# Attention scores laid out as columns in the opening of a four-layer graph network, with four constant fills moved

## The chip, the cores and the metric

The kernel runs on one core of a Trainium2 chip. The metric is the device time of one execution in microseconds (us), as the median of several executions. Five engines run their own instruction lists and meet through semaphores: TensorE (PE; its weight loads are shown apart, as PEld), VectorE (DVE), ScalarE (ACT), GpSimd (POOL) and SyncE (SP), which here issues the DMAs.

## The reference

x is 4096x128, adj is 4096x4096. Four graph layers follow each other, each with a residual and a layer norm. The part that matters is the start of the first one:

```
feat_1 = x @ a[:F];  feat_2 = x @ a[F:]          # one number per node each
e = leaky_relu(feat_1 + feat_2.T, 0.2)
U = softmax(where(adj > 0, e, -9e15), axis=1)
feat = f(x, 0.5*U @ x, rowsum(U*P), coe) ...     # then U @ feat, and three more layers
```

The kernel writes the softmax as products of exponentials of feat_1 and feat_2 with a mask for the sign of their sum, so all that the first layer needs of the scores is feat_1 and feat_2: once as columns (node = partition, 32 tiles of 128 nodes, tile `f12[128, 32, 2]`), and once as rows in DRAM (`scratch_f1` and `scratch_f2`, 4096 numbers each), from which feat_1 is read back, broadcast over the partitions, for every fourth row tile.

## The kernel before

The opening (the first 48 us) loads x in four parts and turns it: for g in 0..7, PE turns four tiles of x (128x128 f32) into one PSUM bank (L1185), ACT copies the bank to `xT` (L1382; `xT` is the tile `feat` in the trace), and PE computes the scores of the group before (L1178): the two columns `acol` are the weights and 512 columns of `xT` stream through, which gives two rows of 512 scores in a bank of its own. ACT copies these two rows to `f2row` (L1379, inside the same loop, after the copies of two groups later) and counts s_fc. SP waits for all eight (L1067) and writes both rows to DRAM (L1068, L1069).

After the loop PE multiplies `a2rep` with the first two groups of `xT` (L1193), which gives feat_1 broadcast, for ACT to copy to `f1g` (L1389). Then it turns the rows of `f2row` back into columns, 32 turns of 2x128 to 128x2 (L1198), and sums the squares of two weight matrices (L1202, which wants the DVE's products of L1526 and L1527, semaphore p_w). Then its main step begins with the turned blocks of adj (L1219).

DVE has the maxima of x (L1518, L1519), the squares (L1526, L1527), then waits for the columns of scores (L1528, s_f 9), copies them to `f12` (L1529), reduces them (L1530 to L1532, s_red) and waits for the sums of squares (L1534, s_f 10). POOL takes the maximum over the partitions (L1334). From L1535 on DVE runs a chain in which each instruction waits for the one before: scalar factors (L1537 to L1549, s_ex), one product of weights (L1552), comparisons of `f1g` with the negated feat_2 (L1507, 32 of them for the first group of row tiles), the columns of factors in `y1` and `y2` (L1576, L1577, and two constant columns each, L1578 and L1579), the first mask (L1619) and then the low halves of `y1` and `y2` (L1586). ACT computes sigmoid and exponentials of two small tiles (L1392 to L1394), waits for s_ex, computes the exponentials of the scores (L1397 to L1400), copies the first turned block of adj (L1430) and fills the high halves of `y1` and `y2` (L1411).

After that, row tiles of adj are worked through in stages: a (the first product of U), b, c and d, with a selective scan behind. Their loops are the same in both kernels.

Of the kernel before, what the change touches and what calls it, by code (L numbers as in the profile page):

```python
# [19 lines left out]
ACT = mybir.ActivationFunctionType  # L20
# [5 lines left out]
P = 128  # L26
N = 4096
D = 128
NT = N // P
BANK = 512  # L30
COLS = D + 3
# [54 lines left out]
def build(nc, A, out):  # L86
    ctx = ExitStack()
    with ctx:
# [7 lines left out]
        y1 = sb("y1", [P, NT, 2 * COLS], F16)  # L96
        y2 = sb("y2", [P, NT, 2 * COLS], F16)
        y1b = sb("y1b", [P, NT, 2 * D], F16)
        y2b = sb("y2b", [P, NT, 2 * D], F16)
        f2row = sb("f2row", [P, N + 4], F32)  # L100
# [5 lines left out]
        idf = sb("idf", [P, P], F32)  # L106
        idb = sb("idb", [P, P], BF16)
        ones = sb("ones", [P, P], F32)
        acol = sb("acol", [P, 2], F32)
# [17 lines left out]
        f12 = sb("f12", [P, NT, 2], F32)  # L127
# [81 lines left out]
        PS = ctx.enter_context(nc.psum_tensor("PS", [P, 8, BANK], F32))  # L209
# [3 lines left out]
        f1d = nc.dram_tensor("scratch_f1", [1, N], F32).ap()  # L213
        f2d = nc.dram_tensor("scratch_f2", [1, N], F32).ap()
# [3 lines left out]
        xT = feat[:, :, :].rearrange("p t d -> p (t d)")  # L218
# [819 lines left out]
        def _(q):  # L1038
# [25 lines left out]
                n_w += 1  # L1064

            q.dma_start(adjt[:, 1, :], adj_rows[1]).then_inc(S["adj1"], 16)
            q.wait_ge(S["s_fc"], 8)  # L1067
            q.dma_start(f1d, f2row[0:1, 0:N]).then_inc(S["s_f1d"], 16)  # L1068
            q.dma_start(f2d, f2row[1:2, 0:N]).then_inc(S["s_f2d"], 16)  # L1069

            def group(g):
                q.dma_start(f1g[:, g % 2, :], f1d[0, g * BANK:(g + 1) * BANK].partition_broadcast(P)).then_inc(S[f"f1_{g % 2}"], 16)
# [93 lines left out]
        def _(p):  # L1166
# [4 lines left out]
            def scores(b):  # L1171

                p.wait_ge(S["s_xT"], b + 1)
                if b == 0:
                    p.wait_ge(S["s_a"], 18)
                if b >= 4:
                    p.wait_ge(S["s_fc"], b - 3)
                p.matmul(PS[0:2, 4 + b % 4, :], acol[:], xT[:, b * BANK:(b + 1) * BANK], start=True, stop=True).then_inc(S["s_f"], 1)  # L1178
            for g in range(8):
                if g % 2 == 0:  # L1180
                    p.wait_ge(S[f"s_x{g // 2}"], 16)
                if g >= 3:
                    p.wait_ge(S["s_xT"], g - 2)
                for k in range(4):
                    ins = p.transpose(PS[:, g % 3, k * P:(k + 1) * P], xs[:, 4 * g + k, :], idf[:])  # L1185
                ins.then_inc(S["s_tr0"], 1)
                if g >= 1:
                    scores(g - 1)
            scores(7)

            p.wait_ge(S["s_a"], 19)
            for g in range(2):
                p.matmul(PS[:, 1 + g, :], a2rep[:], xT[:, g * BANK:(g + 1) * BANK], start=True, stop=True).then_inc(S["s_tr0"], 1)  # L1193
            for b in range(8):
                p.wait_ge(S["s_fc"], b + 1)
                for k in range(4):
                    t = 4 * b + k
                    ins = p.transpose(PS[:, 0, 2 * t:2 * t + 2], f2row[0:2, t * P:(t + 1) * P], idf[0:2, 0:2])  # L1198
            ins.then_inc(S["s_f"], 1)

            p.wait_ge(S["p_w"], 1)
            p.matmul(PS[:, 3, 0:2 * D], ones[:], tb[:, 0:2 * D], start=True, stop=True).then_inc(S["s_f"], 1)  # L1202


            def step(it, par, static):
# [166 lines left out]
        def _(s):  # L1372
            ch = Chain(s, S["a_chain"])
            s.wait_ge(S["s_a"], 17)
            s.activation(acol[:], PS[:, 3, BANK - 2:BANK], ACT.Copy).then_inc(S["s_a"], 1)

            def scores(b):
                s.wait_ge(S["s_f"], b + 1)
                s.activation(f2row[0:2, b * BANK:(b + 1) * BANK], PS[0:2, 4 + b % 4, :], ACT.Copy).then_inc(S["s_fc"], 1)  # L1379
            for g in range(8):  # L1380
                s.wait_ge(S["s_tr0"], g + 1)
                s.activation(xT[:, g * BANK:(g + 1) * BANK], PS[:, g % 3, :], ACT.Copy).then_inc(S["s_xT"], 1)  # L1382
                if g >= 2:
                    scores(g - 2)
            scores(6)
            scores(7)
            for g in range(2):
                s.wait_ge(S["s_tr0"], 9 + g)
                s.activation(f1g[:, g, :], PS[:, 1 + g, :], ACT.Copy).then_inc(S[f"f1_{g}"], 16)  # L1389
# [2 lines left out]
            ch(s.activation(coe[:], coe[:], ACT.Sigmoid))  # L1392
            ch(s.activation(Aneg[:], Aneg[:], ACT.Exp))
            ch(s.activation(Aneg[:], Aneg[:], ACT.Copy, scale=-1.0))  # L1394
            s.wait_ge(S["s_ex"], 1)

            s.activation(EE[:, 0, :], f12[:, :, 1], ACT.Exp, bias=sc[:, 0:1])  # L1397
# [104 lines left out]
        def _(v):  # L1502
            ch = Chain(v, S["v_chain"])
# [21 lines left out]
            v.wait_ge(S["s_w1"], 32)  # L1525
            ch(v.tensor_tensor(tb[:, 0:D], W1[:], W1[:], ALU.mult))  # L1526
            v.tensor_tensor(tb[:, D:2 * D], Wg[:], Wg[:], ALU.mult).then_inc(S["p_w"], 1)  # L1527
            v.wait_ge(S["s_f"], 9)  # L1528
            ch(v.tensor_copy(f12[:, :, :].rearrange("p t k -> p (t k)"), PS[:, 0, 0:2 * NT]))  # L1529
            ch(v.tensor_reduce(red[:, 0:1], f12[:, :, 1], AX_X, ALU.max))  # L1530
            ch(v.tensor_reduce(red[:, 1:2], f12[:, :, 1], AX_X, ALU.min))
            v.tensor_scalar(red[:, 1:2], red[:, 1:2], -1.0, None, ALU.mult).then_inc(S["s_red"], 1)  # L1532
            ch(v.tensor_scalar(nf2[:], f12[:, :, 1], -1.0, None, ALU.mult))
            v.wait_ge(S["s_f"], 10)  # L1534
            ch(v.tensor_reduce(sc[:, 6:8], PS[:, 3, 0:2 * D].rearrange("p (k d) -> p k d", k=2), AX_X, ALU.max))  # L1535
            v.wait_ge(S["s_red"], 2)
            ch(v.tensor_scalar(sc[:, 0:1], stat[:, 0:1], -1.0, None, ALU.mult))  # L1537
# [36 lines left out]
            for y, k in ((y1, 0), (y2, 1)):  # L1574
                for c, E in ((D, EE), (D + 1, EE2)):
                    ch(v.tensor_scalar(y[:, :, c], E[:, k, :], SUMSCALE, None, ALU.mult))  # L1576
                    ch(v.scalar_tensor_tensor(out=y[:, :, COLS + c], in0=E[:, k, :], scalar=SUMSCALE, in1=y[:, :, c], op0=ALU.mult, op1=ALU.subtract))  # L1577
                ch(v.memset(y[:, :, D + 2], 1.0))  # L1578
                ch(v.memset(y[:, :, COLS + D + 2], 0.0))  # L1579
            ch.end(); ch.close()  # L1580

            def firstlow(k, y):
# [295 lines left out]
```

## Time and profile before

| | us |
|---|---|
| median of 3 executions | 1439.96 |
| lowest and highest | 1439.92, 1440.4 |
| profiled execution, its own time | 1439.93 |
| its span in the profile | 1437.3 |
| PE busy | 1234.8 (86%) |
| DVE busy | 1210.2 (84%) |
| ACT busy | 593.5 (41%) |

The profiled execution is 2.6 us longer than its span; what lies outside belongs to the start and the end. The busy times say little about this change, which lies in the opening alone: it is read from the waits and the timeline of that stretch.

### The profile page before, as it was taken

What the parts mean: (1) busy time and instruction counts of PE and PEld (TensorE: products, weight loads), DVE (VectorE), ACT (ScalarE), POOL (GpSimd) and SP (SyncE); (2) the same over time, 40 slices, a digit from 0 to 9 for tenths busy, and PEclk for the clock granted to TensorE, in tenths of its full rate; (3) what the DMA queues carried; (4) which work ended last, traced back from release to release, by engine and by line L of the source; (5) the groups of instructions that cost most, each with busy time, mean ns of one, the idle gap of its engine ahead of it and who ended that gap; (6) DMA issues with size and microseconds to landing.
All of it is one profiled execution on the core that took longest, in us unless ns stands there. A gap on an engine that the chain in (4) does not pass through costs nothing. (4 is left out here: it accounts for less than half of the span.)

```text
span 1437.3 us, 27487 instructions
## 1 busy us (share of the span) xinstructions
PE 1234.8 (86%) x8473; PEld 873.4 (61%) x8473; DVE 1210.2 (84%) x2343; ACT 593.5 (41%) x953; POOL 507.4 (35%) x273
## 2 busy tenths in 40 slices
PE   6399989999799999989998986789779787977664
PEld 3288878888588888878886765533334243323222
DVE  6989979996888888867776664799999999999996
ACT  6645544554011111122221336346637735663432
POOL 0000000000562222211210000188867867886882
PEclk9699999999899999999999999999999999999898
DMA  8389998997578888768777755388968877896982
GB/s 270 110 284 357 351 349 289 355 346 275 207 268 296 291 293 293 272 215 262 261 264 268 245 179 183 109 279 282 310 218 285 298 253 259 281 307 221 300 299 76
DMA packets 99870, 379.59 MB, mean 264 GB/s; under 512 B 11852, under 2 KB 24918, under 8 KB 91606
## 3 DMA queue, kind: packets, MB, share of 16 engines
q1 hardware_dynamic: 95624, 376.72, 76.4%
q10 hardware_dynamic: 4176, 2.10, 0.5%
q8 instruction: 25, 0.41, 0.1%
q14 instruction: 45, 0.37, 0.1%
HBM read 342.56 MB, written 36.21 MB: 264 GB/s over the span
## 5 line engine op out<-in xcount | busy, mean ns | idle before, releaser
L632 POOL TENSOR_TENSOR s2T<-feat,adjt 128x1024 f32<-128x1024 f32 x128 | 386.7, 3022 | 273.4 <-DVE room L1734 174.7
L676 DVE TENSOR_TENSOR_SCAN y<-PS,state,s2T 128x1024 f32<-128x1024 f32 x128 | 299.6, 2341 | 8.6 <-ACT PS L554 8.1
L461 PE MATMUL PS<-mT,idf 128*128 128x512 f32 x350 | 171.4, 619 | 56.4 <-DVE mT L669 56.4
L554 ACT ACTIVATE PS<-y2b,Aneg 128x1024 f32<-128x1024 f32 (+1 forms) x128 | 141.8, 1115 | 157.7 <-DVE y L676 156.4
L1445 ACT ACTIVATE rstd<-mv,sc 128x1 f32<-128x1 f32 x96 | 28.3, 295 | 320.3 <-DVE mv L1729 320.3
L461 PEld LDWEIGHTS PS<-mT,idf 128*128 128x128 f32 x350 | 63.4, 193 | 159.7 <-DVE mT L669 97.6
L1233 PE MATMUL PS<-y,s1T 128*128 128x262 f16 x1024 | 135.8, 281 | 28.3 <-DVE y L1586 18.4
L1723 DVE SCALAR_TENSOR_TENSOR adjt<-adjt 128x1024 f32<-128x1024 f32 (+1 forms) x86 | 145.2, 1688 | 13.8 <-DVE room L1734 10.3
L1430 ACT ACTIVATE mT<-PS 128x1024 fp8e4<-128x1024 bf16 x128 | 124.3, 1024 | 23.0 <-PE PS L1219 22.6
L1339 POOL TENSOR_TENSOR feat<-feat,k 128x1024 f32<-128x1024 f32 x4 | 7.7, 1918 | 349.0 <-DVEq L1715 349.0
L1242 PE MATMUL PS<-y,s2T 128*128 128x262 f16 x1024 | 122.7, 276 | 5.1 <-DVE y L1586 5.1
L1233 PEld LDWEIGHTS PS<-y,s1T 128*128 128x128 fp8e4 x1024 | 98.2, 100 | 43.8 <-issue 28.9
L1261 PE MATMUL PS<-y1b,s1T 128*128 128x256 f16 x1024 | 119.3, 275 | 4.1 <-DVE y2b L1677 4.1
L1268 PE MATMUL PS<-y2b,s2T 128*128 128x256 f16 x1024 | 119.1, 275 | 2.2 <-DVE s2T L1695 2.2
L1310 PE MATMUL PS<-y,s1T 128*128 128x256 f16 x1024 | 120.7, 278 | 0.0
L669 DVE TENSOR_TENSOR mT<-y,adjt 128x1024 f32<-128x1024 f32 x87 | 111.9, 1286 | 3.4 <-PE PS L461 3.4
L1242 PEld LDWEIGHTS PS<-y,s2T 128*128 128x128 fp8e4 x1024 | 99.9, 98 | 22.8 <-DVE y L1586 6.2
L1261 PEld LDWEIGHTS PS<-y1b,s1T 128*128 128x128 fp8e4 x1024 | 100.6, 99 | 16.8 <-DVE y2b L1677 4.4
L1310 PEld LDWEIGHTS PS<-y,s1T 128*128 128x128 fp8e4 x1024 | 102.4, 100 | 13.8 <-issue 0.6
L461 PE MATMUL PS<-room,idf 128*128 128x512 f32 x160 | 82.5, 640 | 32.7 <-DVE room L669 32.7
L1268 PEld LDWEIGHTS PS<-y2b,s2T 128*128 128x128 fp8e4 x1024 | 101.1, 99 | 15.2 <-issue 2.9
L1310 PE MATMUL PS<-y,mT 128*128 128x256 f16 x912 | 108.2, 278 | 2.2 <-DVE y L1775 2.2
(243 smaller groups left out, 1839.9 us busy)
## 6 DMA issues: line engine op xcount, KB each, us to landing
adjt<-scratch_bc SPq DMA_DIRECT2D x256, 512.0 KB, 4.7
adjt<-in_adj_dram SPq DMA_DIRECT2D x32, 2048.0 KB, 10.5
adjt<-in_adj_dram SPq DMA_DIRECT2D x34, 1024.0 KB, 5.2
mT<-scratch_mT SPq DMA_DIRECT2D x64, 512.0 KB, 4.5
adjt<-in_adj_dram SPq DMA_DIRECT2D x54, 512.0 KB, 4.8
scratch_mT<-mT SPq DMA_DIRECT2D x32, 512.0 KB, 10.7
scratch_s1T<-s1T SPq DMA_DIRECT2D x32, 512.0 KB, 9.1
s1T<-scratch_s1T SPq DMA_DIRECT2D x32, 512.0 KB, 3.7
```

The lines of the kernel that those rows point to most:

```text
L461: ins = p.matmul(PS[:, sums_at(h) + b, :], idf[:], hC[i % NHC][:, b * BANK:(b + 1) * BANK], start=False, stop=(n == DS - 1))
L554: s.activation(decay(i), half(dt4, a, h), ACT.Exp, scale=Aneg[:, h, n:n + 1]).then_inc(S["m_dA"], 1)
L632: g.tensor_tensor(dBu[:, i % 2, :], half(dtu4, a, h), BC[:, i % NB, 0, :], ALU.mult).then_inc(S["m_dBu"], 1)
L669: v.tensor_tensor(hC[n % NHC], hh[:, i % 4, :], BC[:, i % NB, 1, :], ALU.mult).then_inc(S["m_hC"], 1)
L676: v.tensor_tensor_scan(hh[:, i % 4, :], decay(i), dBu[:, i % 2, :], state[:, i:i + 1], ALU.mult, ALU.add).then_inc(S["m_h"], 1)
L1233: p.matmul(PS[:, 2 * op, 0:2 * COLS], s1T[:, op, j * P:(j + 1) * P], y1[:, j, :], start=(j == 0), stop=(j == NT - 1))
L1242: ins = p.matmul(PS[:, 2 * op + 1, 0:2 * COLS], s2T[:, op, j * P:(j + 1) * P], y2[:, j, :], start=(j == 0), stop=(j == NT - 1))
L1261: p.matmul(PS[:, 2 * par, 0:2 * D], s1T[:, par, j * P:(j + 1) * P], y1b[:, j, :], start=(j == 0), stop=(j == NT - 1))
L1268: ins = p.matmul(PS[:, 2 * par + 1, 0:2 * D], s2T[:, par, j * P:(j + 1) * P], y2b[:, j, :], start=(j == 0), stop=(j == NT - 1))
L1310: ins = p.matmul(PS[:, par % 2, 0:2 * D], masks4[par][:, j * P:(j + 1) * P], y[:, j, 0:2 * D], start=(j == 0), stop=(j == NT - 1))
L1430: s.activation(mT[:, par, g * 1024:(g + 1) * 1024], PS[:, 4 + g, :].bitcast(BF16), ACT.Copy, saturate=False).then_inc(S["a_adjE"], 1)
L1723: v.scalar_tensor_tensor(out=a, in0=a, scalar=0.0, in1=a, op0=ALU.is_gt, op1=ALU.not_equal, accum_out=cnt[:, "bcd".index(st), bass.ds(it, ...
```

## The change

- Scores: for each of the 32 tiles of 128 nodes PE loads the tile of `xT` as weights and streams the two columns `acol` through it. The result is the columns of scores, and they all lie in one bank, PS[:, 4]. The copies to `f2row` in the loop of ACT are gone, as are the 32 turns after the loop.
- DVE waits for the eight groups (s_f 8) and copies the columns from PS[:, 4]; its wait for the sums of squares is s_f 9.
- Rows: after the sums of squares PE waits for s_red 1 and turns `f12[:, :, k]` (128x32) into 32 rows of 128, for k = 0 and 1; ACT copies 32x256 to `f2row` behind its three small activations, after a wait for s_f 10; SP waits for that one copy and writes each row of scores from 32 partitions.
- Fills: the four constant columns of `y1` and `y2` are written right after L1527, ahead of the wait for the scores.

```diff
-            q.wait_ge(S["s_fc"], 8)
-            q.dma_start(f1d, f2row[0:1, 0:N]).then_inc(S["s_f1d"], 16)
-            q.dma_start(f2d, f2row[1:2, 0:N]).then_inc(S["s_f2d"], 16)
+            q.wait_ge(S["s_fc"], 1)
+            q.dma_start(f1d.rearrange("o (t p) -> (o t) p", p=P), f2row[0:NT, 0:P]).then_inc(S["s_f1d"], 16)
+            q.dma_start(f2d.rearrange("o (t p) -> (o t) p", p=P), f2row[0:NT, P:2 * P]).then_inc(S["s_f2d"], 16)
...
-                if b >= 4:
-                    p.wait_ge(S["s_fc"], b - 3)
-                p.matmul(PS[0:2, 4 + b % 4, :], acol[:], xT[:, b * BANK:(b + 1) * BANK], start=True, stop=True).then_inc(S["s_f"], 1)
+                for t in range(4 * b, 4 * b + 4):
+                    ins = p.matmul(PS[:, 4, 2 * t:2 * t + 2], xT[:, t * P:(t + 1) * P], acol[:], start=True, stop=True)
+                ins.then_inc(S["s_f"], 1)
...
-            for b in range(8):
-                p.wait_ge(S["s_fc"], b + 1)
-                for k in range(4):
-                    t = 4 * b + k
-                    ins = p.transpose(PS[:, 0, 2 * t:2 * t + 2], f2row[0:2, t * P:(t + 1) * P], idf[0:2, 0:2])
-            ins.then_inc(S["s_f"], 1)
-
             p.wait_ge(S["p_w"], 1)
             p.matmul(PS[:, 3, 0:2 * D], ones[:], tb[:, 0:2 * D], start=True, stop=True).then_inc(S["s_f"], 1)
+
+            p.wait_ge(S["s_red"], 1)
+            for k in range(2):
+                ins = p.transpose(PS[0:NT, 0, k * P:(k + 1) * P], f12[:, :, k], idf[:])
+            ins.then_inc(S["s_f"], 1)
...
-            def scores(b):
-                s.wait_ge(S["s_f"], b + 1)
-                s.activation(f2row[0:2, b * BANK:(b + 1) * BANK], PS[0:2, 4 + b % 4, :], ACT.Copy).then_inc(S["s_fc"], 1)
...
+            s.wait_ge(S["s_f"], 10)
+            s.activation(f2row[0:NT, 0:2 * P], PS[0:NT, 0, 0:2 * P], ACT.Copy).then_inc(S["s_fc"], 1)
             s.wait_ge(S["s_ex"], 1)
...
-            v.wait_ge(S["s_f"], 9)
-            ch(v.tensor_copy(f12[:, :, :].rearrange("p t k -> p (t k)"), PS[:, 0, 0:2 * NT]))
+            for y in (y1, y2):
+                ch(v.memset(y[:, :, D + 2], 1.0))
+                ch(v.memset(y[:, :, COLS + D + 2], 0.0))
+            v.wait_ge(S["s_f"], 8)
+            ch(v.tensor_copy(f12[:, :, :].rearrange("p t k -> p (t k)"), PS[:, 4, 0:2 * NT]))
...
-            v.wait_ge(S["s_f"], 10)
+            v.wait_ge(S["s_f"], 9)
...
-                ch(v.memset(y[:, :, D + 2], 1.0))
-                ch(v.memset(y[:, :, COLS + D + 2], 0.0))
```

## Rows read from the trace of the kernel before

**Rows 1.** Waits, 0 to 60 us: who waited for whom, total us, times, longest

```profile
DVE f L1529 <- PE PS L1198: 7.5, 1, 7.5
```

**Rows 2.** Timeline, 0 to 40 us: start us, us, engine, line, op, out<-in

```profile
19.02 1.98 PE L1193 MATMUL PS<-feat,a2rep 128*128 128x512 f32 x4
...
20.93 2.17 PE L1198 MATMUL PS<-idf,f2row 2*128 2x2 f32 x32
...
23.04 0.70 PE L1202 MATMUL PS<-tails,ones 128*128 128x256 f32 x2
23.14 0.23 DVE L1529 COPY f<-PS 128x64 f32<-128x64 f32 x1 [7.53 <-PE PS L1198]
...
24.12 0.42 DVE L1535 TENSOR_REDUCE sc<-PS 128x2 f32<-128x256 f32 x1
```

**Rows 3.** Waits of DVE, 24 to 80 us: the only one for another engine

```profile
DVE s1T L1619 <- ACT mT L1430: 0.4, 1, 0.4
```

**Rows 4.** Timeline: the fills and the instruction behind them; the square before the wait

```profile
15.32 0.29 DVE L1527 TENSOR_TENSOR tails<-Wg 128x128 f32<-128x128 f32 x1
...
47.41 0.09 DVE L1579 MEMSET y<- 128x32 f16 x1 [0.18 <-DVE y L1578]
47.53 1.23 DVE L1619 TENSOR_TENSOR s1T<-mT,s1r 128x1024 int32<-128x1024 int32 x1
```

**Rows 5.** Timeline: the loop of turns (L1185) and scores (L1178) on PE

```profile
5.24 1.97 PE L1185 MATMUL PS<-idf,xs 128*128 128x128 f32 x8 [2.80 <-DMA xs<-in_x_dram]
7.14 1.87 PE L1178 MATMUL PS<-feat,acol 128*2 128x512 f32 x2
...
10.48 0.66 PE L1185 MATMUL PS<-idf,xs 128*128 128x128 f32 x4
11.06 1.02 PE L1178 MATMUL PS<-feat,acol 128*2 128x512 f32 x2
12.01 0.66 PE L1185 MATMUL PS<-idf,xs 128*128 128x128 f32 x4
```

**Rows 6.** Timeline and source view: weight loads of 128x128 f32 beside short matmuls

```profile
1061.46 1.75 PEld L473 LDWEIGHTS PS<-wout,s1T 128*128 128x128 f32 x15 [0.24 <-issue]
927.41 0.50 PEld L1321 LDWEIGHTS PS<-red,ones 128*128 128x128 f32 x2 [0.74 <-ACT f2row L1489]
L1321 PEld LDWEIGHTS PS<-red,ones x2: 288/313/338, 927.4 to 927.6; 128*128 128x128 f32 x2
```

**Rows 7.** Source views: duration ns min/median/max, first and last start us

```profile
L1178 PE MATMUL PS<-feat,acol x16: 591/592/1057, 7.1 to 18.5; 128*2 128x512 f32 x16
L454 PE MATMUL PS<-y1b,tails x4: 1061/1061/1201, 927.9 to 930.6; 128*128 128x512 f32 x4
```

**Rows 8.** Stretches: length, PE, PEld, DVE, ACT, POOL busy, granted clock, DMA share, GB/s

```profile
29.50:32.90 3.40, 1.86 (x16) 1.55 (x16) 3.30 (x12) 3.35 (x4) 0.00 (x0) 0.50 0.95 400
619.90:623.30 3.40, 1.46 (x9) 1.09 (x10) 2.30 (x7) 1.40 (x5) 0.00 (x0) 1.00 0.00 0
623.40:626.80 3.40, 1.40 (x8) 0.74 (x6) 2.60 (x9) 0.92 (x3) 0.37 (x1) 0.50 0.58 181
879.30:882.70 3.40, 1.38 (x13) 1.26 (x14) 2.27 (x10) 1.50 (x4) 0.00 (x0) 1.00 0.22 88
882.80:886.20 3.40, 3.40 (x34) 3.06 (x32) 0.83 (x4) 2.86 (x3) 0.00 (x0) 1.00 0.03 4
```

**Rows 9.** Timeline: matmuls within the second and the fourth of these stretches

```profile
620.29 0.46 PE L1293 MATMUL PS<-W,room 128*128 128x128 f32 x2
881.49 1.47 PE L1310 MATMUL PS<-y,s1T 128*128 128x256 f16 x12
```

**Rows 10.** Timeline, 20 to 80 us: what ACT, DVE and PE do behind the new waits

```profile
26.98 0.32 ACT L1397 ACTIVATE EE<-f,sc 128x32 f32<-128x32 f32 x1 [1.97 <-DVE sc L1549]
...
31.98 0.25 DVE L1557 TENSOR_SCALAR Es<-EE,sc 128x64 f32<-128x64 f32 x1
...
68.30 1.91 PE L1219 MATMUL PS<-idb,adjt 128*128 128x128 bf16 x16
```

More of the change, by code:

```diff
@@ L1382, in _ @@
                 s.activation(xT[:, g * BANK:(g + 1) * BANK], PS[:, g % 3, :], ACT.Copy).then_inc(S["s_xT"], 1)
[L1383 to L1386, printed above, removed]
             for g in range(2):
```

## The prediction, made before the changed kernel was run

> **What bounds the kernel now.** The change touches only the opening, so I read that stretch, not the busy shares. I began with the waits of the first 60 us [rows 1]: DVE stands 7.5 us for the 32 small turns of PE (L1198), its longest wait there. The timeline [rows 2] shows the order on PE: L1193 at 19.02, L1198 from 20.93 to 23.10, L1202 from 23.04 to 23.74. DVE copies the columns at 23.14, and reduces the sums of squares at 24.12 (L1535). Then I asked for all waits of DVE from 24 to 80 us [rows 3]: 0.4 us for another engine, the rest its own chain. So from 24.12 to about 79 us DVE is the path, and a shift of L1535 is a shift of everything behind it. Every later stage follows in a chain of semaphores and there is no work against a fixed clock time, so I carry the shift to the end one for one. The sum is made against the profiled execution, 1439.93 us (span 1437.3 and 2.6 around it), 0.03 below the median of 1439.96.
>
> **The fills.** A fill takes 0.09 us behind a wait of 0.18 for the instruction before it, and the next instruction follows 0.12 after its start [rows 4]. A pair costs 0.27 + 0.27 + 0.03 = 0.57 us, and there are two pairs: 1.14 us off DVE's path. In their new place they run from 15.61 (end of L1527 [rows 4]) to about 16.75, ahead of the wait that ends at 23.14 [rows 2]. The cover is that wait; it is gone only if the scores were there before 16.75, and no case below reaches that. Gain: 1.14 us.
>
> **The scores, price of one.** Today a group costs 0.58 us for four turns (10.48 to 11.06) and 0.95 us for the scores (11.06 to 12.01) [rows 5]. The new group has four f32 matmuls, and the profile counts each f32 matmul as two instructions with a weight load each (L1178 is x2 for one matmul [rows 5]). So eight loads of 128x128 f32, each with two columns streaming. What a load costs at this rate the trace shows twice. At L473 15 loads take 1.75 us with 0.19 for the last, so 0.111 us from one to the next, beside matmuls of 128 columns [rows 6]. That is an upper bound at full clock, since the 128 columns may set it; the lower bound is the small turns of L1198, 0.065 us each (2.17 us by 32, less the tail [rows 2]). At L1321, the only place with an f32 load of this size and four columns, two loads with durations of 288 and 338 ns lie in 0.50 us [rows 6], 0.16 to 0.21 us from start to start, and the matmuls right behind it (L454) last 1061 ns [rows 7], against the 592 of L1178 with the same 512 columns. That is the lower clock level, 1.2 GHz. I take 0.11 us at 2.4 GHz and 0.22 at 1.2 (double, as the durations and the streaming double), with 0.065 to 0.12 and 0.16 to 0.235 as ends. The Trainium skill (TensorE: Matmul & The Clock Gate, section LDWEIGHTS (loading the stationary operand)) gives a load about its columns over 1.2 in ns, whatever the rows, and names no clock level beside it. That would be 107 ns at either level; L473 agrees, L1321 and the small turns don't. By it alone the result is rival 4.
>
> **Which clock.** This decides the sign. At the start PE runs at 1.2 GHz: the first pass of the scores lasts 1057 ns as at L454, both last 1.87 us together, and most later passes 592 [rows 5, 7]. So the clock rose after eight turns and a full matmul of 512 columns, without a gap between them. The new kernel takes those streaming matmuls away and leaves turns, and loads with two columns. What PE did before the clock fell or failed to rise elsewhere stands in five stretches [rows 8]. From 29.5 to 32.9 PE made sixteen turns in a row (1.86 us busy) and stayed at 0.50. Ahead of 623.3 it was busy 1.46 us with nine matmuls, among them short f32 ones like L1293 [rows 9], with 1.09 us of weight loads, and the granted clock fell from 1.00 to 0.50. Ahead of 882.7 it was busy less, 1.38 us, but with twelve matmuls of 256 columns in one run [rows 9], and the clock stayed at 1.00. So short matmuls and loads, which the profile calls busy, did not hold the clock where a run of long ones did. The new loop is turns and short ones only, which is the first two cases and not the third. I expect 1.2 GHz through the whole score loop.
>
> **The sum at 1.2 GHz.** A group of turns costs 0.95 us (1.90 for eight, 5.24 to 7.14 [rows 5]). From 7.14: eight groups of scores at 8 x 0.22 = 1.76 make 14.1 us, six more groups of turns 5.7, end at 26.9. L1193 has four passes in 1.91 us now (19.02 to 20.93 [rows 2]); less some 0.2 for the switch and doubled it is 3.4, to 30.3. L1202 doubles to about 1.2: 31.5. DVE's L1529 to L1533 fit in between (1.0 us from 23.14 to 24.12 [rows 2]), so what is late is the sums of squares: in the old kernel they were ready while DVE reduced, in the new one DVE waits for L1202, which stands behind L1193 in PE's order. L1535 moves from 24.12 to 31.55, +7.4 us; less 1.14 for the fills: +6.3 us. That is 1439.96 + 6.3 = **1446.3 us**. With the ends of the load price (64 loads): 0.16 gives 3.9 less, 1442.4; 0.235 gives 1.0 more, 1447.3.
>
> **The rest of the change, at no cost.** The 32 turns of L1198 (2.1 us of PE) are gone; that is in the sum, since L1202 follows L1193. ACT loses eight copies in the loop; no one waits for ACT there once they are gone, as PE needs 1.5 us or more for a group and ACT one copy. PE's new wait for s_red stands ahead of two turns and of L1219; DVE gives s_red within 1.0 us of its copy (23.14 to 24.12 [rows 2]), near 28, long before L1202 is done, so it costs nothing. ACT's new wait and copy stand ahead of the exponentials L1397. Now ACT is ready for them 1.97 us before 26.98 [rows 10], at 25.0, which is 4.1 after L1193's end on PE (20.93 [rows 2]). In the new kernel that is 30.3 + 4.1 = 34.4, and with about 0.5 for the copy L1397 starts at 34.9, +7.9, where DVE moved +7.4. DVE asks for them at L1557, 31.98 [rows 10], over 4 us after they are ready, so 0.5 more is covered, as is the fill of y1 behind it. On SP the writes of the rows move to about 35, and behind them the load of adj tile 2 to about 40; even with 10 us to land it is there by 50, and PE turns that tile only at 68.3 [rows 10], later in the new kernel. Writing from 32 partitions instead of one is as small a transfer and changes nothing there.
>
> **Rivals.**
> 1. *Full clock.* If short matmuls hold the clock as well as long ones, it rises near 9 us as now. Then a group of scores costs 0.89 instead of 0.95; over seven groups 0.4 us less; L1193 starts at 18.6, L1202 ends at 18.6 + 1.91 + 0.70 = 21.2, L1535 starts at 21.25 instead of 24.12. 2.9 + 1.14 = 4.0 us gained: 1435.9 (1433.2 with loads of 0.065, 1436.4 with 0.12). For it: the profile calls PE busy without a gap in such work, and the clock held through L1198, whose 32 short turns stood beside the long L1193. Against it: the five stretches [rows 8]. It ends on the other side; what decides is whether the clock rises before 12 us and stays.
> 2. *Half of each.* The clock rises somewhere within the loop, or one of the long L1193 passes brings it up: each group at full clock saves about 1.3 us, so 2 to 4 us off the first sum, 1440.5 to 1444; I put it at 1443.
> 3. *It doesn't shorten DVE's wait, at any clock.* Weight load and matmul don't overlap for such small ones: 0.22 us each at 2.4 GHz. Seven groups cost 0.8 us more each, 5.7 in all; L1535 at about 27.3, +3.2 - 1.14 = +2.1: 1442. L473 speaks against it.
> 4. *The loads don't slow with the clock.* 0.11 us each also at 1.2 GHz, turns and L1193 slow all the same: 64 x 0.11 = 7.0 less than the forecast, 1439.3. L1321's 0.16 to 0.21 speaks against it.
>
> **How the numbers follow.** The forecast (1.2 GHz throughout) has 0.56, with a range of its own from 1442.4 to 1448.5 (the load price, and 1 to 2 us for where later rises and falls of the clock meet the shifted stages). Rival 1 has 0.29, rival 2 0.08, rival 3 0.03, rival 4 0.04. The range that holds 8 in 10 must reach rival 1: 1435.4 to 1448.2. A measurement of this kernel can tell about 0.2%, 2.9 us, from no change. Faster by more: 0.25 (most of rival 1). Within: 0.10 (the rest of it, rival 4 and the low parts of 2 and 3). Slower: 0.65.
>
> **What would show it.** L1178 in the new profile: 64 loads, about 0.22 us apart throughout and a granted clock of 0.50 beside them (or groups of turns that keep taking 0.95 us). If they are 0.11 apart from 9 us on, rival 1 holds. DVE's wait ahead of L1529 grows to about 10 us from 7.5 less the fills, and a second wait appears at L1535 for L1202, 3 to 4 us (under 2 at full clock). L1619 should start at 47.53 + 6.3 = 53.8. ACT's wait at L1397 should vanish. The prediction is wrong if the loads don't double with the clock, if the clock rises in spite of the short matmuls, or if stage a absorbs the shift.

## The result and the profile after

The changed kernel takes 1447.52 us (median of five, 1444.04 to 1449.3), beside 1440.4 for the kernel before. The ratio is 1.0044, with a 95% interval of 1.0027 to 1.006: slower, by 0.3% to 0.6%. The profiled execution took 1449.3 us, with a span of 1446.6.

First the loop of turns (L1185) and scores (L1177) on PE, in the timeline of the kernel after: start us, duration us, engine, line, what it writes and reads. It answers [rows 5].

```profile
5.34 1.97 PE L1185 MATMUL PS<-idf,xs 128*128 128x128 f32 x8 [2.89 <-DMA xs<-in_x_dram]
7.14 1.87 PE L1177 MATMUL PS<-acol,feat 128*128 128x2 f32 x8
...
9.55 1.83 PEld L1177 LDWEIGHTS PS<-acol,feat 128*128 128x128 f32 x8
...
12.00 1.83 PEld L1177 LDWEIGHTS PS<-acol,feat 128*128 128x128 f32 x8
...
22.02 3.41 PE L1177 MATMUL PS<-acol,feat 128*128 128x2 f32 x16
25.30 3.76 PE L1193 MATMUL PS<-feat,a2rep 128*128 128x512 f32 x4
```

From the loads of one group to those of the next it is 2.45 us (9.55 to 12.00), where the old kernel took 1.53. Eight loads last 1.83 with 0.33 for the last, so 0.21 us from one to the next, and this pace holds to the end of the loop at 25.2. The source view gives the durations, ns min/median/max, then first and last start:

```profile
L1177 PEld LDWEIGHTS PS<-acol,feat x64: 287/333/337, 7.1 to 25.0; 128*128 128x128 f32 x64
L1185 PE MATMUL PS<-idf,xs x32: 421/421/477, 5.3 to 21.8; 128*128 128x128 f32 x32
```

A turn never takes less than 421 ns, where most turns of the kernel before take 273. These are 1.2 GHz numbers throughout. The column of the granted clock does not show it here, though the prediction named a 0.50 in it as its sign. For 13 to 25 us it reads 1.00 (length, PE, PEld, DVE, ACT, POOL busy, clock, DMA share, GB/s):

```profile
13.00:25.00 12.00, 12.00 (x60) 12.00 (x59) 2.88 (x12) 2.44 (x5) 0.00 (x0) 1.00 0.90 324
```

The first value other than 1.00 in this profile comes after 35 us. Ahead of the first change of clock that a profile holds, the column is no evidence here, and the durations have to be asked. The same row shows PE and its loads busy for all of the 12 us.

Then DVE, in the timeline, which answers [rows 2] and [rows 4]:

```profile
25.54 0.22 DVE L1525 COPY f<-PS 128x64 f32<-128x64 f32 x1 [8.89 <-PE PS L1177]
...
28.85 0.66 PE L1195 MATMUL PS<-tails,ones 128*128 128x256 f32 x2
...
29.62 0.42 DVE L1531 TENSOR_REDUCE sc<-PS 128x2 f32<-128x256 f32 x1 [3.13 <-PE PS L1195]
...
33.39 0.30 ACT L1390 ACTIVATE EE<-f,sc 128x32 f32<-128x32 f32 x1
...
51.91 1.23 DVE L1613 TENSOR_TENSOR s1T<-mT,s1r 128x1024 int32<-128x1024 int32 x1
```

The columns come 2.4 us later than before although 32 turns are gone, and DVE then waits 3.1 us more for the sums of squares: 5.5 us later at this point. The first mask starts at 51.91 instead of 47.53, 4.4 us later, since the fills are out of DVE's path. ACT starts its exponentials without a wait. The sums themselves took 0.66 us, no more than at full clock (0.70 before): the clock rose at the end of the matmuls of 512 columns ahead of them (L1193), not in the loop. In the second profile of the same kernel it rose a little later, the sums took 1.06 us and DVE reduced them at 29.99.

### The profile page after: what moved, and what is told of

The parts are those of the page before. It is cut to its first block and busy times, and to the rows that moved or that the text cites. A ratio compares the mean times of both kernels' runs of the same rounds, so it can differ in the third digit from the quotient of the medians.

```text
span 1446.6 us, 27513 instructions
## 1 busy us (share of the span) xinstructions
PE 1249.0 (86%) x8491; PEld 891.0 (62%) x8491; DVE 1209.2 (84%) x2343; ACT 589.8 (41%) x946; POOL 507.0 (35%) x273
## 5 line engine op out<-in xcount | busy, mean ns | idle before, releaser
L676 DVE TENSOR_TENSOR_SCAN y<-PS,state,s2T 128x1024 f32<-128x1024 f32 x128 | 299.5, 2341 | 9.9 <-ACT PS L554 9.5
L1308 PE MATMUL PS<-y,s1T 128*128 128x256 f16 x1024 | 126.2, 286 | 0.0
L1231 PEld LDWEIGHTS PS<-y,s1T 128*128 128x128 fp8e4 x1024 | 98.4, 100 | 43.3 <-issue 27.5
L1308 PEld LDWEIGHTS PS<-y,s1T 128*128 128x128 fp8e4 x1024 | 105.2, 103 | 16.5 <-issue 0.6
L1266 PEld LDWEIGHTS PS<-y2b,s2T 128*128 128x128 fp8e4 x1024 | 100.6, 98 | 13.5 <-issue 1.9
L1308 PE MATMUL PS<-y,mT 128*128 128x256 f16 x912 | 105.1, 274 | 2.3 <-DVE y L1769 2.2
```

Source lines behind the costliest of these rows:

```text
L676: v.tensor_tensor_scan(hh[:, i % 4, :], decay(i), dBu[:, i % 2, :], state[:, i:i + 1], ALU.mult, ALU.add).then_inc(S["m_h"], 1)
L1231: p.matmul(PS[:, 2 * op, 0:2 * COLS], s1T[:, op, j * P:(j + 1) * P], y1[:, j, :], start=(j == 0), stop=(j == NT - 1))
L1266: ins = p.matmul(PS[:, 2 * par + 1, 0:2 * D], s2T[:, par, j * P:(j + 1) * P], y2b[:, j, :], start=(j == 0), stop=(j == NT - 1))
L1308: ins = p.matmul(PS[:, par % 2, 0:2 * D], masks4[par][:, j * P:(j + 1) * P], y[:, j, 0:2 * D], start=(j == 0), stop=(j == NT - 1))
```

## The experiments

Each median stands beside that of the kernel before on the same chip (19 to 35 executions of it, 5 to 12 of the other). "First mask" is the start of DVE's first mask in the profiled execution (L1619 before), the point at which the opening hands over.

| kernel | first mask, us | median, us | before, us | ratio, 95% interval |
|---|---|---|---|---|
| before | 47.53 | | 1442.3 | |
| changed, again | 52.27 | 1447.93 | 1442.34 | 1.0041, 1.0028 to 1.0054 |
| fills only | 46.92 | 1441.47 | 1442.31 | 0.9995, 0.9983 to 1.0007 |
| delay of 4.4 us only | 51.59 | 1446.41 | 1442.31 | 1.003, 1.0018 to 1.0043 |
| changed, sums first | 49.12 | 1443.27 | 1442.31 | 1.0005, 0.9994 to 1.0015 |
| changed, warm start | 49.35 | 1444.02 | 1442.34 | 1.0017, 1.0003 to 1.0031 |
| changed, clock held | 45.21 | 1439.54 | 1442.31 | 0.9984, 0.9973 to 0.9994 |
| held, sums first | 43.27 | 1438.47 | 1442.34 | 0.9974, 0.9964 to 0.9984 |
| held by one, sums first | 41.63 | 1435.66 | 1442.34 | 0.9958, 0.9945 to 0.9971 |
| the same, again | 41.39 | 1437.02 | 1441.77 | 0.9963, 0.995 to 0.9976 |
| rows, fills, warm start | 45.62 | 1439.74 | 1441.77 | 0.9983, 0.9973 to 0.9993 |

**Is it the clock?** The changed kernel, with streaming work of no use added on PE:

```diff
+            for k in range(28):
+                p.matmul(PS[:, 7, 0:P], idb[:], idb[:], start=True, stop=True)
+            def stream(g):
+                for k in range(2):
+                    p.matmul(PS[:, 7, :].rearrange("p (k n) -> p k n", k=4), idb[:], idb[:].unsqueeze(1).broadcast_to([P, 4, P]), start=True, stop=True)
...
                 ins.then_inc(S["s_tr0"], 1)
+                stream(g)
                 if g >= 1:
                     scores(g - 1)
```

> The changed kernel with work of no use that keeps TensorE streaming: 28 matmuls of 128 bf16 columns before x arrives, and two of 512 columns in each group ahead of the scores. Theory (the loads are slow because the clock stays at 1.2 GHz): the loads of the scores lie 0.11 us apart instead of 0.21, a group takes 1.9 us instead of 2.46 in spite of its extra work, L1193 starts near 20.6 instead of 25.2, VectorE's L1531 near 23.2 instead of 29.6; 5 to 6 us below the changed kernel. Rival (a load before a matmul of two columns costs 0.21 us at any clock): a group takes 2.7 us, L1193 starts near 27 and the time is 2 us above the changed kernel.

Loads of the scores in the source view of that kernel, whose L1183 is L1177 of the changed one:

```profile
L1183 PEld LDWEIGHTS PS<-acol,feat x64: 190/192/192, 8.2 to 20.3; 128*128 128x128 f32 x64
```

And its timeline of PE, with the added matmuls (L1175) and the turns (L1191):

```profile
10.16 0.95 PE L1183 MATMUL PS<-acol,feat 128*128 128x2 f32 x8
10.97 0.64 PE L1191 MATMUL PS<-idf,xs 128*128 128x128 f32 x4
11.44 0.59 PE L1175 MATMUL PS<-idb 128*128 128x512 bf16 x2
11.87 0.95 PE L1183 MATMUL PS<-acol,feat 128*128 128x2 f32 x8
```

A load takes 190 to 192 ns instead of 333, and a group 1.71 us instead of 2.45 with two more matmuls in it. Its product behind the loop starts at 20.4 instead of 25.3. The first mask comes 6.7 to 7.1 us earlier than in the two profiles of the change, and the time falls by 8 us, 1447.9 to 1439.5, below the kernel before. The rival (a load of 0.21 us at any clock) is out: more work, less time. The column layout was slow because of PE's clock.

**Does short work fail to raise the clock, or to hold it too?** The same with the 28 matmuls ahead of x alone.

```diff
+            for k in range(28):
+                p.matmul(PS[:, 7, 0:P], idb[:], idb[:], start=True, stop=True)
+
             def scores(b):
```

> The changed kernel with the 28 matmuls ahead of x alone, and no streaming work in the loop. Theory (the short matmuls do not hold the clock): the clock is up when the first turns start, the first group or two go at full speed, then the loads are 0.21 us apart again and a group takes 2.46 us; L1193 starts at 23 to 24.5 instead of 25.2, and the time is 1 to 2 us under the changed kernel. Rival (only the rise fails for want of streaming; once up, the clock is held by short matmuls too): all groups at 1.3 us, L1193 starts near 16 to 17, the time is 8 us under the changed kernel.

Timeline of PE of that kernel (L1180 are the scores):

```profile
8.24 0.95 PE L1180 MATMUL PS<-acol,feat 128*128 128x2 f32 x8
9.80 1.71 PE L1180 MATMUL PS<-acol,feat 128*128 128x2 f32 x8
12.26 1.71 PE L1180 MATMUL PS<-acol,feat 128*128 128x2 f32 x8
```

And one stretch of it, in the columns used above:

```profile
9.50:23.00 13.50, 13.50 (x68) 13.50 (x66) 6.21 (x15) 2.98 (x5) 0.00 (x0) 0.50 0.94 319
```

Two groups ran at full speed, then eight matmuls that had taken 0.95 us took 1.71, and the rest of the loop went by at a granted clock of 0.50, with PE and its loads busy for every one of the 13.5 us. Here the change of clock is on record. Short matmuls behind weight loads neither raised nor held the clock. The first mask starts 2.6 us earlier than in the first profile of the change: DVE has the scores 2.4 earlier, at 23.14 instead of 25.54, of which 2.1 are the two groups and 0.3 the turns ahead of them. The median is 3.9 us under that of the changed kernel where 1 to 2 were expected; its twelve executions spread from 1436.7 to 1447.8, so I read no more into the difference.

**The wait for the sums.** L1195 moved ahead of L1193 in the changed kernel:

```diff
-            p.wait_ge(S["s_a"], 19)
-            for g in range(2):
-                p.matmul(PS[:, 1 + g, :], a2rep[:], xT[:, g * BANK:(g + 1) * BANK], start=True, stop=True).then_inc(S["s_tr0"], 1)
             p.wait_ge(S["p_w"], 1)
             p.matmul(PS[:, 3, 0:2 * D], ones[:], tb[:, 0:2 * D], start=True, stop=True).then_inc(S["s_f"], 1)
+            p.wait_ge(S["s_a"], 19)
+            for g in range(2):
+                p.matmul(PS[:, 1 + g, :], a2rep[:], xT[:, g * BANK:(g + 1) * BANK], start=True, stop=True).then_inc(S["s_tr0"], 1)
```

> The changed kernel with the sums of squares (L1195) ahead of L1193 on TensorE. Theory (3.1 us of the loss is VectorE waiting for the sums behind the broadcast product): VectorE's wait of 3.1 us at L1531 vanishes, but ScalarE's chain is 1.2 us later and holds the exponentials back, so the path gains 2 us: 1445.5. Rival (the wait is covered by something else that is as late): no change against the changed kernel, 1447.5.

DVE reduces the sums at 26.61 instead of 29.62 and has one wait left in the stretch. The waits of DVE, 15 to 60 us (the two others are the fills' own):

```profile
DVE f L1525 <- PE PS L1177: 8.9, 1, 8.9
```

The first mask starts 2.8 us earlier than in the first profile of the change and 3.15 earlier than in the second (49.12), nearly the whole wait. The median is 4.7 us under the changed kernel's, 1443.27 beside 1447.93. That is more than the opening gives, but the spread of single executions doesn't tell the two apart. I had expected 2, with ACT as the new late one: its exponentials started at 33.79, only 0.4 later than before the move and not 1.2, and DVE didn't wait for them.

**The fills.** The kernel before, with only the four fills moved as in the change:

```diff
+            for y in (y1, y2):
+                ch(v.memset(y[:, :, D + 2], 1.0))
+                ch(v.memset(y[:, :, COLS + D + 2], 0.0))
             v.wait_ge(S["s_f"], 9)
```

> The kernel before with the four fills alone moved ahead of the wait for the scores. Theory (fills are 1.14 us of VectorE's path, hidden in the new place): L1619 starts at about 46.4 us instead of 47.5, and the time is 1.1 us below before, 0.08%, less than a measurement can tell. Rival (the fills delayed nothing, or cost something in the new place): L1619 stays at 47.5.

The time was 0.8 us lower, too little to tell from nothing (0.9983 to 1.0007). In this profile the copy of the scores started at 23.60 instead of 23.14, for no reason in the edit, and the first mask came 23.32 us behind it, where it was 24.39 before: 1.07 us saved, as the 1.14 had it.

**What a late opening costs.** The kernel before with nothing of the change, and four reductions on DVE ahead of the wait for the sums:

```diff
+            for k in range(3):
+                v.tensor_reduce(rstd8[:, k:k + 1], xs[:, 8 * k:8 * k + 8, :].rearrange("p t d -> p (t d)"), AX_X, ALU.max)
+            v.tensor_reduce(rstd8[:, 3:4], xs[:, 24:29, :].rearrange("p t d -> p (t d)"), AX_X, ALU.max)
             v.wait_ge(S["s_f"], 10)
```

> The kernel before with four reductions of x, 4.4 us in all, put on VectorE ahead of its wait for the sums of squares; nothing of the change is in it. VectorE's path past the opening is then late by 4.4 us, as in the changed kernel. Theory A (the shift of the opening is carried one for one and the rest of the loss of the changed kernel is its own): 4.4 us over before, 0.31%. Theory B (a shifted start meets TensorE's falls to the low clock in other places and costs more): 6 to 9 us over before, with one or two more stretches of granted clock 0.50 than before, at the same places as in the changed kernel (near 80, 770 and 860 to 900 us).

The first mask was 4.06 us late and the median 4.1 us over before, with an interval of 2.6 to 6.2. One for one, theory A; of theory B's 6 to 9 us the interval reaches only the low edge. The profiles look like theory B. Source view of the scans (L676), first and last start us, in the kernels before, after and with the delay:

```profile
L676 DVE TENSOR_TENSOR_SCAN y<-PS,state,s2T x128: 2325/2343/2351, 929.9 to 1413.4; 128x1024 f32<-128x1024 f32 x128
```

```profile
L676 DVE TENSOR_TENSOR_SCAN y<-PS,state,s2T x128: 2324/2341/2350, 938.1 to 1422.7; 128x1024 f32<-128x1024 f32 x128
```

```profile
L676 DVE TENSOR_TENSOR_SCAN y<-PS,state,s2T x128: 2324/2341/2351, 935.7 to 1420.8; 128x1024 f32<-128x1024 f32 x128
```

After is 4.4 us late at the first mask, 8.2 at the first scan and 9.3 at the last; the delay alone goes 4.1, 5.8, 7.4. About 2.4 us of that can be the profiled execution of before, which with 1439.93 lay that far below the median of 1442.3 that 35 later executions gave (1436.8 to 1446.8). Part of theory B did come true: from 80 to 100 us the granted clock is 1.00 in the profile of before, 0.91 after and 0.90 with the delay alone. The lower clock from 740 to 800 us (0.91 instead of 0.94) and from 860 to 900 (0.87 instead of 0.91) says nothing on it, since the kernel with the fills alone, whose opening is early, has both too. How much of the excess is either, these profiles don't separate. Of the kernel after, the same question once more:

> The changed kernel once more, beside more executions of the kernel before, for the size of the loss. Theory A (the loss is the 4.4 us by which the opening is late, and what the first profile shows beyond it is where the two executions stood in their own spread): 4 to 5 us over before, 0.3%, and a profile whose VectorE is 4.4 us late at the first mask and between 3 and 10 us at the end. Theory B (the changed kernel loses 2 us or more in later stages as well): 6.5 us or more over before, 0.45%.

It gave 1447.93 and 5.6 us over before, with the opening 4.7 us late. The interval, 4.0 to 7.8 us, holds theory A and reaches theory B; whether the changed kernel loses another microsecond in the later stages stays open. The table as a whole speaks for one for one: in all ten rows the median lies over or under that of before by what the first mask is late or early, from 6.1 us early to 4.7 late, to within 1.4 us and in eight of them to within 0.8.

**A kernel that beats both.** The pieces together: the held clock and the sums first, then with one matmul a group instead of two.

```diff
             def stream(g):
-                for k in range(2):
+                for k in range(1):
                     p.matmul(PS[:, 7, :].rearrange("p (k n) -> p k n", k=4), idb[:], idb[:].unsqueeze(1).broadcast_to([P, 4, P]), start=True, stop=True)
```

> The held clock (28 matmuls first, two of 512 columns in each group) and the sums of squares ahead of L1193, together. Theory: VectorE's wait of 1.3 us for the sums goes, nothing else is late, the first mask starts at 43.9 us (47.5 before), 3.6 us under before: 1438.7 against 1442.3. Rival (ScalarE's chain is then the late one): the first mask stays at 45.2, as with the held clock alone, 1439.5.

> As the last one, with one matmul of 512 columns in each group instead of two. Theory if one is enough to hold the clock: a group takes 1.50 us instead of 1.71, the first mask starts at 42.4 and the time is 1.5 us lower still, 1437.2. If one is not enough: the clock falls within the loop, a group takes 2.7 us from there on, and the first mask starts near 50, 2 to 3 us over before.

Timeline of PE and DVE with one matmul a group (L1183 the scores, L1199 the sums):

```profile
11.87 0.95 PE L1183 MATMUL PS<-acol,feat 128*128 128x2 f32 x8
13.36 0.95 PE L1183 MATMUL PS<-acol,feat 128*128 128x2 f32 x8
...
18.30 0.23 DVE L1532 COPY f<-PS 128x64 f32<-128x64 f32 x1 [1.65 <-PE PS L1183]
...
19.28 0.42 DVE L1538 TENSOR_REDUCE sc<-PS 128x2 f32<-128x256 f32 x1
...
41.63 1.23 DVE L1620 TENSOR_TENSOR s1T<-mT,s1r 128x1024 int32<-128x1024 int32 x1
```

With two, the first mask came at 43.27, earlier than the 43.9 expected, and the time was 1438.47. With one the clock still held (a group is 1.49 us, 11.87 to 13.36), DVE waits only 1.65 us for the scores and not at all for the sums, and the first mask is at 41.63, 5.9 us before that of the kernel before. How much of this is the layout, and how much only the warm start? The kernel before with the fills moved and the 28 matmuls:

```diff
+            for k in range(28):
+                p.matmul(PS[:, 7, 0:P], idb[:], idb[:], start=True, stop=True)
+
             def scores(b):
```

> The kernel before (scores as rows) with the fills moved and the 28 matmuls ahead of x: what the old layout reaches at a held clock. Its own 512-column matmuls hold the clock. Theory: the clock is up when the turns start, 0.8 us off the first eight turns and 0.9 off the first scores, with the fills 2.5 to 3 us under before in the opening (first mask near 44.8), 1439.6. So the column layout with its clock held by one matmul a group (first mask at 41.6) is 3 us better than the row layout at full clock. Rival (the gain of the last runs is the warm start and not the layout): first mask near 42 here too, and 1436.

> The column layout with the warm start, one matmul of 512 columns a group and the sums first, again, on the same chip as the row layout with the warm start: 6 us under before, 3 us under the row layout, if the opening's 5.9 us (first mask 41.6 against 47.5) are carried one for one; less if part of the 6.7 us seen last time was luck.

The row layout with the same start has its first mask at 45.62 (0.8 later than expected) and takes 1439.74. On the same chip the column layout with its clock held takes 1437.02, 4.75 us under before and 2.7 under the rows; its two tests give 4.75 and 6.7 us, around the 5.9 of the opening (6.1 in the second profile).

These 2.7 us are not the layout alone, since the order on PE differs too. With its clock held but the sums still behind L1193, and two added matmuls a group, the column layout had its first mask at 45.21 and took 1439.54: about the same as the rows. And the rows have an order of their own to mend. In their kernel the broadcast product (L1196) still stands ahead of the turns that DVE waits for (L1201), though the last copy of scores that these turns want is done on ACT at 18.81 (start, duration, engine):

```profile
18.11 1.98 PE L1196 MATMUL PS<-feat,a2rep 128*128 128x512 f32 x4
18.22 0.59 ACT L1382 ACTIVATE f2row<-PS 2x512 f32<-2x512 f32 x1 [0.27 <-PE PS L1181]
20.02 2.17 PE L1201 MATMUL PS<-idf,f2row 2*128 2x2 f32 x32
22.30 0.23 DVE L1535 COPY f<-PS 128x64 f32<-128x64 f32 x1 [5.81 <-PE PS L1201]
```

Turns and sums moved ahead of that product would bring the scores up to 1.9 us earlier, by an estimate from these rows. This kernel was not run. Of the 4.0 to 4.2 us by which the opening of the column kernel is ahead of the rows, about half may thus be order. That the layout is worth something at full clock is likely; how much is not shown.

## Why the prediction was right, point by point

**The sign and the cause held.** The step that decided was the clock: the loop would lose the streaming matmuls that hold it, and go at 1.2 GHz. All 64 loads did, and with the clock held the same loads kept the price of full clock. The warm start added that the short work of this loop doesn't keep the clock up either, once it is up. The two stretches that I had compared [rows 8], one busier in which the clock fell and one less busy in which it stayed, pointed the right way, and busy time of short work told nothing.

**The price of a load** was 0.22 us and measured 0.21 at 1.2 GHz. At full clock the source is the kernel with the clock held:

```profile
8.23 1.08 PEld L1183 LDWEIGHTS PS<-acol,feat 128*128 128x128 f32 x8
18.51 1.97 PEld L1183 LDWEIGHTS PS<-acol,feat 128*128 128x128 f32 x16
```

Eight more loads cost 0.89 us, 0.111 each, exactly what L473 had said. (Eight loads of a group by themselves last longer than that, because the first of them starts early, under the matmul ahead of it.) The Trainium skill (TensorE: Matmul & The Clock Gate, section LDWEIGHTS (loading the stationary operand)) divides the columns by 1.2 to get a load's ns and has no clock in it, which makes 107 ns for 128 columns, by an estimate from that rule. In these runs the same load takes 0.111 or 0.21 us by the clock, so the rule fits the first only. Rival 4, the same price at either clock, is out.

**The turns** were mis-sized: I charged 0.95 us a group from the first eight, and 2.45 - 1.71 = 0.74 was measured, as the loads of the scores start 0.21 us ahead of their first matmul, under the last turns. Six groups make 1.3 us of it, and 64 loads at 0.214 instead of 0.22 another 0.4: the loop ended at 25.2 and not 26.9. The last 0.2 lie behind the loop, where the sum had 1.2 us for L1202 at the low clock and the clock was up again by then (0.66; in the second profile 1.06). So the sums were reduced at 29.62 instead of 31.55, and the opening lost 4.4 us where the sum had 6.3.

**The total came out near for a second reason.** 1446.3 was said and 1447.5 measured, but my sum started from 1439.96, the median of three executions at the low end of the spread. From 1442.3 the same sum would have given 1448.6; the opening's real 4.4 us gives 1446.7, with 1447.5 and 1447.9 measured. So an opening 1.9 us too long made up for a start 2.3 us too low, and that the total came so near is luck. The loss between the first two medians is 7.1 us with an interval of 3.9 to 8.6; the repeat beside 20 executions of before has 5.6, with 4.0 to 7.8, and the opening was 4.7 us late in it.

**The second wait** was foreseen, at L1531 for the sums: 3.1 us, where 3 to 4 were named, and 8.9 ahead of L1525 where about 10 were. **The fills** gave 1.07 for 1.14. **The moves at no cost** cost nothing: ACT has no wait at its exponentials any more (33.39, where 34.9 was said), and DVE none for them; SP's load of adj tile 2 is issued at 35.33, landed after 7.9 us, and no wait for it follows.

**The rivals.** Full clock (0.29, 1435.9) didn't happen in the change. With work added to hold the clock, and with the sums first, the layout takes 1435.7 to 1437.0, but that is another kernel than the one of the rival. Half of each (1443) is what the warm start alone gives, 1444.0. No overlap of load and matmul (rival 3) is refuted by the 0.95 us for eight pairs at full clock.

## What to carry to other kernels

A matmul turned round, so that the large operand is loaded and few columns stream, saves the turns behind it but can take away the streaming that held PE's clock, as it did here. All PE work of that stretch then ran at half speed, with PE busy for all of it. Ask what else streams in such a stretch. If nothing does, plain matmuls of 512 columns between the short ones can be worth more than they cost: here one in each group of 1.49 us, with 28 short ones ahead of the first data (whether these are needed was not tested). When work is taken out between two products, look at which of the two the next engine waits for, and put that one first.

## What was not expected of the hardware

The granted clock reads 1.00 in the changed kernel from 13 to 25 us while each turn lasts 421 ns, against 273 at full clock; ahead of the first recorded change the durations told the clock and the column didn't. One bf16 matmul of 512 columns in each group of 1.49 us, beside four turns and eight loads with two columns, was enough to hold 2.4 GHz, where without it the clock fell after two groups. And the time of this kernel, unchanged, spreads over 10 us (1436.8 to 1446.8 in 35 executions), more than its first three executions showed (0.5 us).
